# The row of node numbers behind the one-hot matrices S of a two-layer graph network is read from PSUM in place of SBUF

## The chip, the cores and the metric

The kernel runs on one core of one Trainium2 chip. The metric is the device time of one execution in microseconds (us); lower is better. Three executions of the kernel before took 4866.17, 4845.2 and 4842.87 us, so the median is 4845.2 us. The execution that the profiler recorded, from which every row below is taken, took 4875.24 us.

## The reference, cut to what matters

A graph has N = 12,500 nodes with C = 128 features each and E = 200,000 edges, sorted by their destination. Each edge has one of R = 10 types, the place of the largest of ten of its 42 attributes. A layer takes, for every node and type, the mean of the features of the edges' sources, multiplies each mean with the type's 128x128 matrix, sums over the types, and adds the node's own features times a root matrix and a bias:

```python
def _rgcn_layer(x, src, dst, edge_type, w_rel, root, bias):
    seg = dst * NUM_REL + edge_type
    sums = jax.ops.segment_sum(x[src], seg, num_segments=N * NUM_REL)
    cnt = jax.ops.segment_sum(jnp.ones(seg.shape, x.dtype), seg, num_segments=N * NUM_REL)
    mean = (sums / jnp.maximum(cnt, 1.0)[:, None]).reshape(N, NUM_REL, -1)
    return jnp.einsum('nrd,rdo->no', mean, w_rel) + x @ root + bias

edge_type = jnp.argmax(msg[:, 16:-16], axis=1)
h = jax.nn.relu(_rgcn_layer(x, src, dst, edge_type, w_rel1, root1, b1))
out = _layernorm(x + _rgcn_layer(h, src, dst, edge_type, w_rel2, root2, b2))
```

## The kernel before, in words

The edges are cut into tiles of 128; eight tiles are an oct, and half an oct is a quad. The nodes are cut into 98 blocks of 128. The main loop takes steps s = 0 to 97, each with the octs 2s and 2s+1 and one block of nodes; seven steps are a lap (PER = 7), and the same loop runs for layer 0 and then for layer 1. The buffers of octs (rows, S, idx_s, hit) have seven slots. Layer 0 ends at about 2467 us of the span, and layer 1 begins at about 2485 us. The five engines run their own programs and wait for each other by semaphores:

- POOL (GpSimd) gathers. `gather` (lines 1304 to 1307) starts one indirect DMA that brings 128 rows of the node table, one for each edge of a tile, into `rows`. Each oct has eight of them, and waits for its indices (`idx_ready`, line 1327). POOL does nothing else in the loop.
- ACT (ScalarE) gives out these indices. `next_indices` (from line 1468) waits until TensorE has finished an oct (`agg_ready`) and then copies the indices of the oct seven later into the same slot (line 1466). So POOL may run seven octs ahead and no further. ACT also takes the products of TensorE out of PSUM, in order (`take_block`, line 1495 on), and does the ReLU.
- DVE (VectorE) makes for each oct the matrix S: for each of the 8 tiles, 128 edges by 140 columns, a one where the column's number is that of the edge's (node, type) place. This is `make_S` (line 1815): a comparison of the row of column numbers `iota_c`, which lies in SBUF, with `comb_t`, also in SBUF. In layer 0 DVE also finds the edge types (`make_types`, `take_types`), makes the smaller one-hots (`make_hits`, lines 1809 and 1811) and counts (line 1836). In both layers it adds TensorE's sums from PSUM onto the ring of node sums (line 1863), and adds up the products of a block (`add_up`, line 1899).
- PE (TensorE) multiplies the rows with S into the four banks `ps_agg` (`aggregate`, lines 1585 to 1605; it waits for `S_ready`, for the rows, and for banks that DVE has emptied), and multiplies the finished means with the weights into `ps_y` (`transform`, lines 1611 to 1627). A step of PE is: in layer 0 `turn_types(s + 2)`, then `aggregate` of oct 2s, `transform` of block s - 2, and `aggregate` of oct 2s+1.
- SP (SyncE) starts the plain loads and stores.

PSUM has eight banks: four `ps_agg`, three `ps_y`, and `ps_misc`. In layer 0 `turn_types` (lines 1560 to 1566) is the only user of `ps_misc` in the loop: it writes the edge types of a step, turned, into columns 0 to 15, and DVE's `take_types` (line 1798 on) reads them. At the end of layer 0 some counts go through columns 300 to 309.

DVE's step is: the fold of the ring (once in a lap), `take_types(s + 2)`, then for each of the two halves `make_hits`, `make_S` for an oct of the next step, and `add_oct` for an oct of this step; between the halves come the reciprocals, `make_types(s + 3)` and `add_up(s - 3)`. In layer 1 the parts for types, hits and counts fall away.

Of the kernel before, what the change touches and what calls it, by code (L numbers as in the profile page):

```python
# [19 lines left out]
GT = 8  # L20
# [1064 lines left out]
TCOL = TWIN * R  # L1085
# [18 lines left out]
def gnn_kernel(nc, x, src, dst, edge_attr, w_rel1, root1, b1, w_rel2, root2, b2, out, table1, table2,  # L1104
# [5 lines left out]
    with ctx:  # L1110
        def sb(name, shape, dt=F32):
            return ctx.enter_context(nc.sbuf_tensor(name, shape, dt))

        def ps(name):
            return ctx.enter_context(nc.psum_tensor(name, [P, 512], F32))

        def sem(name):
            return ctx.enter_context(nc.semaphore(name))
# [31 lines left out]
        S_ready = sem("S_ready")  # L1150
# [34 lines left out]
        iota_c = sb("iota_c", [P, TCOL])  # L1185
# [8 lines left out]
        S = sb("S", [P, PER, GT, TCOL])  # L1194
# [57 lines left out]
        ps_agg = [ps(f"ps_agg{q}") for q in range(4)]  # L1252
        ps_y = [ps(f"ps_y{k}") for k in range(3)]
        ps_misc = ps("ps_misc")
        tp_bank = [*ps_y, ps_misc]

        htab = table2[0:N, :]
# [22 lines left out]
        def bc1(ap, n, w):  # L1280
            return ap.rearrange("p (u w) -> p u w", u=1).to_broadcast([P, n, w])
# [255 lines left out]
        def _(pe):  # L1537
# [21 lines left out]
            with pe.If(fast > 0):  # L1559
                def turn_types(s):  # L1560

                    pe.wait_ge(typ_ready, s + 1)
                    for h in range(2):
                        ins = t_.matmul(ps_misc[:, h * GT:(h + 1) * GT], lhsT=typ_a[:, h, :], rhs=pick[:, :],  # L1564
                                        start=True, stop=True)
                    ins.then_inc(typ_turned, 1)

                def offsets(g):
                    _, off = nc.values_load_multi_w_load_instructions(
                        off_i[0:1, bass.ds(g * GT, GT)], engines=(PE_,), min_val=0, max_val=OFFMAX,  # L1570
                        skip_runtime_bounds_check_because=IN_RANGE)
                    return off

                def turn_counts(bank, at, k):
                    return t_.matmul(bank[:, at:at + R], lhsT=cnt_ring[:, k * P:(k + 1) * P], rhs=fourth[:, :],
                                     start=True, stop=True)

                def count(bank, sl, h):

                    t_.matmul(bank[:, CCOL:RCOL],  # L1580
                              lhsT=hit_typ[:, sl, 4 * h:4 * h + 4, :].rearrange("p c r -> p (c r)"),
                              rhs=hit[:, sl, 4 * h:4 * h + 4, :].rearrange("p c w -> p (c w)"),
                              start=True, stop=True)

                def aggregate(l, i, o, off, last, rc=None):
                    g = i * (2 * PER) + (l * OCTS + o)
                    pe.wait_ge(S_ready, g + 1)
                    pe.wait_ge(rows_in[o % PER], rows_there(l, i, o, last))
                    for h in range(2):
                        bank = ps_agg[o % 2 * 2 + h]  # L1590
                        pe.wait_ge(agg_taken, g * 2 + (h + 1))
                        if l == 0:
                            if h == 0:
                                pe.wait_ge(hit_ready, g + 1)
                            count(bank, o % PER, h)
                            if h == 0 and rc is not None:
                                pe.wait_ge(agg_taken, rc[1] + 4)
                                turn_counts(bank, RCOL, rc[0])
                        t_.matmul(bank[:, 0:QCOL], lhsT=zero_b[:, 0:P], rhs=zero_b[:, 0:QCOL],  # L1599
                                  start=True, stop=False)  # L1600
                        for c in range(4):
                            j = 4 * h + c
                            ins = t_.matmul(bank[:, bass.ds(off[j] * R, TCOL)], lhsT=rows[:, o % PER, j, :],  # L1603
                                            rhs=S[:, o % PER, j, :], start=False, stop=(c == 3))
                        ins.then_inc(agg_ready, 1)

                def turn_x(k, there):
                    pe.wait_ge(x_loaded[k], there)
                    return t_.transpose(ps_y[2][:, 3 * C:4 * C], x_in[:, k, :], ident[:, :])

                def transform(l, b, k, quads, there=None):
                    bb = b + l * NBLOCK
                    pe.wait_ge(agg_taken, quads + (l * QUADS + 4))
                    for q in range(3):
                        pe.wait_ge(y_taken, bb * 3 + (q + 1))
                        if q == 2 and isinstance(b, int) and b == 0:
                            pe.wait_ge(xt_taken, l + 1)
                        if q == 2 and there is not None:
                            turn_x((k + 1) % PER, there)
                        for c in range(min(4, R - 4 * q)):  # L1620
                            r = 4 * q + c
                            ins = t_.matmul(ps_y[q][:, c * C:(c + 1) * C], lhsT=ring[:, r, k * P:(k + 1) * P],  # L1622
                                            rhs=wall[l][:, r, :], start=True, stop=True)
                        if q == 2:
                            ins = t_.matmul(ps_y[q][:, 2 * C:3 * C], lhsT=xt_s[:, :], rhs=root[l][:, :],  # L1625
                                            start=True, stop=True)
                        ins.then_inc(y_ready, 1)

                for l in range(2):
                    if l == 0:  # L1630
                        turn_types(0)
                        pe.wait_ge(typ_taken, 1)
                        turn_types(1)
                    else:
                        pe.wait_ge(rc_done, NBLOCK)
                        pe.wait_ge(y_taken, NBLOCK * 3 + 3)
                    turn_x(0, l * (LAPS * 16) + 16).then_inc(xt_ready, 1)
                    pe.wait_ge(weights_in[l], 32)
                    for i, first, last in laps(pe):
                        for k in range(PER):  # L1640
                            s = i * PER + k
                            behind = not (first and k < 2)
                            if l == 0 and not (last and k >= PER - 2):
                                pe.wait_ge(typ_taken, s + 2)
                                turn_types(s + 2)
                            if k == 2 and not first:
                                pe.wait_ge(fold_done, i + l * (LAPS - 1))
                            off = offsets(i * (2 * PER) + 2 * k)
                            aggregate(l, i, 2 * k, off, last, ((k - 2) % PER, s * 4 - 2) if behind else None)
                            if behind:  # L1650
                                transform(l, s - 2, (k - 2) % PER, s * 4 - 2,
                                          (i if k > 0 else i - 1) * 16 + (l * LAPS * 16 + 16))
                            off = offsets(i * (2 * PER) + 2 * k + 1)
                            aggregate(l, i, 2 * k + 1, off, last)
                    for b in (NBLOCK - 2, NBLOCK - 1):
                        if l == 0:
                            pe.wait_ge(agg_taken, QUADS + 4)
                            if b == NBLOCK - 1:
                                pe.wait_ge(rc_done, b)
                            turn_counts(ps_misc, 300, b % PER).then_inc(rc_turned, 1)  # L1660
                        transform(l, b, b % PER, QUADS, (l + 1) * LAPS * 16 if b < NBLOCK - 1 else None)

        @blk.vector
        def _(dve):
            v_ = nc.vector
            steps = [0]

            def link(ins):

                steps[0] += 1  # L1670
                ins.then_inc(own, 1)
                dve.wait_ge(own, steps[0])
# [83 lines left out]
            for c in range(1, 4):  # L1756
# [3 lines left out]
            link(v_.tensor_scalar(spread[:, :, :], bc(iota_c[:, 0:16], 16, GT), pm[:, 0:1], -1.0, ALU.is_equal,  # L1760
                                  ALU.mult))

            fast = dve.value_load(flag_i[0:1, 0:1], min_val=0, max_val=1)
            with dve.If(fast < 1):

# [5 lines left out]
            with dve.If(fast > 0):  # L1771
# [41 lines left out]
                                     ).then_inc(hit_ready, 1)  # L1813

                def make_S(g, sl):
                    v_.tensor_tensor(S[:, sl, :, :], bc1(iota_c[:, :], GT, TCOL),  # L1816
                                     bc(comb_t[:, bass.ds(g * GT, GT)], GT, TCOL), ALU.is_equal).then_inc(S_ready, 1)

                def places(g):
# [108 lines left out]
                for l in range(2):  # L1928
# [3 lines left out]
                    for i, first, last in laps(dve):  # L1932
                        for k in range(PER):
                            s = i * PER + k
# [70 lines left out]
```

## Time and profile before

| what | value |
|---|---|
| median of three executions | 4845.2 us |
| profiled execution | 4875.24 us |
| its span, from the first to the last instruction | 4873.6 us |
| mean granted TensorE clock | 0.673 |
| POOL busy | 3145.0 us, 65% |
| PE busy | 2373.3 us, 49% |
| DVE busy | 2275.3 us, 47% |
| ACT busy | 950.3 us, 19% |

How to read it: "busy" is the time in which an engine executes an instruction that does work; waits, register and branch instructions don't count. The time that an engine stands idle before an instruction is put down to what released it: "ACT idx_s L1466" means that the copy of indices on ACT, line 1466, came last; "issue" means that the engine waited for nothing that the profile shows; "remote" is a wait whose source the profile does not name. The chain of waits is followed back from the last instruction to whatever released each step.

In the rows, L1305 is line 1305 of the kernel, and "S<-iota_c,comb_t 128x1120 f32" an instruction that writes S from iota_c and comb_t, 128 partitions by 1120 elements. A row of a window of time gives its start and end, its length, then busy time and number of instructions of what is asked for (one line's, or one engine after another: PE, weight loads of PE, DVE, ACT, POOL), then the granted TensorE clock as a share of full speed, the busy share of the DMA engines, and the GB/s that they moved.

### The profile page before, as it was taken

Reading aid. Unit: us, or ns where it says so; the run is one execution under the profiler, and the core shown is the slowest. Engines: PE = TensorE matmul, PEld = TensorE weight load, DVE = VectorE, ACT = ScalarE, POOL = GpSimd, SP = SyncE. Lnnn points to the kernel's source line nnn. Section 1 sums busy time; section 2 is a strip of 40 time slices with the busy share of each in tenths; the row PEclk is TensorE's granted clock in tenths of the full one; section 3 lists DMA queues with packets and bytes.
Section 4 is the critical chain, followed back from the end, with each engine's and each line's share of the span. In section 5 each row is a group of like instructions: output and inputs, shape, how many; then the busy total and the mean of one; then the engine's idle time right before and its main releaser. Section 6 shows DMA issues by size and latency. Waiting matters only on the chain.

```text
span 4873.6 us, 55995 instructions
## 1 busy us (share of the span) xinstructions
PE 2373.3 (49%) x12375; PEld 2074.7 (43%) x12376; DVE 2275.3 (47%) x5257; ACT 950.3 (19%) x3133; POOL 3145.0 (65%) x3140
## 2 busy tenths in 40 slices
PE   2454455544454445444533544445455454554555
PEld 2344444444444444444533444444344443443445
DVE  5555555555555555555632433333343343433435
ACT  0111111111211111111211211212121121111213
POOL 7666666665665666666646666666666666666663
PEclk8666666666666666676665666666676666666667
DMA  4222222222222222222111111111111111111111
GB/s 100 60 63 60 64 62 63 62 62 60 59 63 59 62 62 60 63 63 59 48 38 47 54 51 52 52 52 52 53 51 52 50 53 53 50 53 52 52 52 37
DMA packets 206602, 275.41 MB, mean 57 GB/s; under 512 B 62732, under 2 KB 156428, under 8 KB 206444
## 3 DMA queue, kind: packets, MB, share of 16 engines
q0 software_dynamic: 100032, 205.07, 14.7%
q1 hardware_dynamic: 101534, 67.96, 4.8%
q10 hardware_dynamic: 4878, 0.86, 0.1%
q14 instruction: 130, 1.06, 0.1%
q8 instruction: 28, 0.46, 0.0%
HBM read 260.85 MB, written 12.80 MB: 56 GB/s over the span
## 4 chain that ended last, share of the span: by engine, by line
another core or an unknown queue 26%; issue 14%; DVE 12%; PE 7%; DVEq 5%; ACT 1%; ACTq 0%
DVE z_s L1899 4%; PE ps_agg L1603 4%; DVE ring L1863 3%; PE ps_y L1622 2%; DVE S L1816 2%; DVE cnt_ring L1836 1%; DVEq L1820 1%; ACT prod L1504 1%; DVEq L1836 1%; PE ps_agg L1599 1%; DVEq L1826 1%; DVEq L1857 0%; DVEq L1863 0%; DVEq L1856 0%
## 5 line engine op out<-in xcount | busy, mean ns | idle before, releaser
L1305 POOL DMA_INDIRECT rows<-table,idx_s x1563 | 1568.4, 1003 | 827.4 <-issue 476.4
L1305 POOL DMA_INDIRECT rows<-in_x_dram,idx_s x1507 | 1510.6, 1002 | 825.2 <-issue 450.9
L1603 PE MATMUL ps_agg<-S,rows 128*128 128x140 f32 x6272 | 1351.7, 352 | 835.3 <-issue 829.5
L1603 PEld LDWEIGHTS ps_agg<-S,rows 128*128 128x128 f32 x6272 | 1216.5, 249 | 985.2 <-issue 964.1
L1863 DVE TENSOR_TENSOR ring<-ps_agg,ring 128x440 f32 x784 | 483.2, 616 | 1525.6 <-remote 1357.3
L1622 PE MATMUL ps_y<-wall,ring 128*128 128x128 f32 x3920 | 742.8, 345 | 834.9 <-issue 526.4
L1622 PEld LDWEIGHTS ps_y<-wall,ring 128*128 128x128 f32 x3920 | 678.2, 255 | 900.5 <-issue 561.1
L1836 DVE TENSOR_TENSOR cnt_ring<-ps_agg,cnt_ring 10x14 f32 x1568 | 264.3, 169 | 725.7 <-remote 362.5
L1899 DVE TENSOR_REDUCE z_s<-prod 128x128 f32<-128x1536 f32 (+1 forms) x196 | 562.7, 2871 | 21.6 <-issue 15.3
L1466 ACT COPY idx_s<-idx_t 128x8 uint32 (+1 forms) x385 | 84.3, 219 | 2461.8 <-remote 2235.6
L1504 ACT ACTIVATE prod<-ps_y,rc_s 128x128 f32<-128x128 f32 x1960 | 527.7, 391 | 6.2
L1816 DVE TENSOR_TENSOR S<-iota_c,comb_t 128x1120 f32<-128x1120 f32 x392 | 517.6, 1320 | 21.0 <-issue 19.2
L1599 PE MATMUL ps_agg<-zero_b 128*128 128x440 bf16 x784 | 343.9, 439 | 157.6 <-issue 135.1
L1511 ACT COPY ring<-zero_f 128x1280 f32<-128x1280 f32 x196 | 265.3, 1354 | 0.0
L1489 ACT ACTIVATE h_s<-z_s 128x128 f32<-128x128 f32 x98 | 30.4, 310 | 981.6 <-issue 509.3
L1564 PE MATMUL ps_misc<-pick,typ_a 128*128 128x8 bf16 x196 | 21.0, 175 | 342.0 <-DVE typ_a L1794 185.6
L1599 PEld LDWEIGHTS ps_agg<-zero_b 128*128 128x128 bf16 x784 | 103.2, 132 | 197.8 <-issue 173.2
L1564 PEld LDWEIGHTS ps_misc<-pick,typ_a 128*128 128x128 bf16 x196 | 13.5, 105 | 364.6 <-issue 188.1
L1580 PE MATMUL ps_agg<-hit,hit_typ 128*128 128x56 bf16 x392 | 83.0, 212 | 132.8 <-issue 127.6
L1625 PE MATMUL ps_y<-root,xt_s 128*128 128x128 f32 x392 | 99.7, 327 | 96.0 <-issue 94.8
L1625 PEld LDWEIGHTS ps_y<-root,xt_s 128*128 128x128 f32 x392 | 78.1, 236 | 100.3 <-issue 100.3
L1493 ACT ACTIVATE std<-mv,eps 128x1 f32<-128x1 f32 x98 | 28.9, 295 | 411.4 <-DVE mv L1906 222.5
(114 smaller groups left out, 1044.6 us busy)
## 6 DMA issues: line engine op xcount, KB each, us to landing
attr<-in_edge_attr_dram SPq DMA_DIRECT2D x97, 336.0 KB
rows<-table,idx_s POOLq DMA_INDIRECT x1563
rows<-in_x_dram,idx_s POOLq DMA_INDIRECT x1507
x_in<-in_x_dram SPq DMA_DIRECT2D x97, 64.0 KB
table<-h_s SPq DMA_DIRECT2D x97, 64.0 KB
x_in<-table SPq DMA_DIRECT2D x97, 64.0 KB
prod<-in_x_dram SPq DMA_DIRECT2D x97, 64.0 KB
out_dram<-o_s SPq DMA_DIRECT2D x97, 64.0 KB
```

Of the source, the lines that this page charges most:

```text
L1305: pool.indirect_dma_start(out=rows[:, slot, j, :], out_offset=None, in_=(x, htab)[l][:, :], in_offset=bass.IndirectOffsetOnAxis(ap=at, axi ...
L1466: a_.copy(idx_s[:, slot, :], idx_t[:, bass.ds(col * GT, GT)]).then_inc(idx_ready, 1)
L1504: ins = a_.activation(prod[:, 2 + r, :], ps_y[q][:, c * C:(c + 1) * C], ACT.Copy, scale=rc_s[:, r:r + 1])
L1511: a_.copy(ring[:, :, at * P:(at + 1) * P], zero_f[:, 0:1].rearrange("p (a u) -> p a u", a=1) .to_broadcast([P, R, P])).then_inc(ring_zeroe ...
L1599: t_.matmul(bank[:, 0:QCOL], lhsT=zero_b[:, 0:P], rhs=zero_b[:, 0:QCOL], start=True, stop=False)
L1603: ins = t_.matmul(bank[:, bass.ds(off[j] * R, TCOL)], lhsT=rows[:, o % PER, j, :], rhs=S[:, o % PER, j, :], start=False, stop=(c == 3))
L1622: ins = t_.matmul(ps_y[q][:, c * C:(c + 1) * C], lhsT=ring[:, r, k * P:(k + 1) * P], rhs=wall[l][:, r, :], start=True, stop=True)
L1625: ins = t_.matmul(ps_y[q][:, 2 * C:3 * C], lhsT=xt_s[:, :], rhs=root[l][:, :], start=True, stop=True)
L1816: v_.tensor_tensor(S[:, sl, :, :], bc1(iota_c[:, :], GT, TCOL), bc(comb_t[:, bass.ds(g * GT, GT)], GT, TCOL), ALU.is_equal).then_inc(S_rea ...
L1836: ins = v_.tensor_tensor(win, bank[32 * c:32 * c + R, at:at + TWIN], win, ALU.add)
L1863: v_.tensor_tensor(win, bank[:, 0:QCOL].rearrange("p (n r) -> p r n", r=R), win, ALU.add).then_inc(agg_taken, 1)
L1899: v_.tensor_reduce(out=z_s[:, :], in_=prod[:, lo:hi, :].rearrange("p r o -> p o r"), op=ALU.add, axis=AX.X).then_inc(red_done, 1)
```

## The change

A second copy of the row of column numbers, called `iota_p`, is put into columns 320 to 459 of the PSUM bank `ps_misc`; DVE copies it there once, in the setup. `make_S` reads this copy in place of `iota_c`. PE, before it writes the bank in `turn_types(s + 2)`, waits in addition until S of oct 2s+1 is made (`S_ready` at 2s + 2). That wait stands in layer 0 only, in steps 0 to 95. No instruction changes its place on any engine.

```diff
         ps_misc = ps("ps_misc")
+        iota_p = ps_misc[:, 320:320 + TCOL]
         tp_bank = [*ps_y, ps_misc]
...
                             if l == 0 and not (last and k >= PER - 2):
                                 pe.wait_ge(typ_taken, s + 2)
+                                pe.wait_ge(S_ready, s * 2 + 2)
                                 turn_types(s + 2)
...
+            link(v_.tensor_copy(iota_p, iota_c[:, :]))
+
             fast = dve.value_load(flag_i[0:1, 0:1], min_val=0, max_val=1)
...
                 def make_S(g, sl):
-                    v_.tensor_tensor(S[:, sl, :, :], bc1(iota_c[:, :], GT, TCOL),
+                    v_.tensor_tensor(S[:, sl, :, :], bc1(iota_p, GT, TCOL),
                                      bc(comb_t[:, bass.ds(g * GT, GT)], GT, TCOL), ALU.is_equal).then_inc(S_ready, 1)
```

## Rows read from the trace of the kernel before

**Rows 1.** The page: busy time by engine; the chain's shares by engine.
```profile
PE 2373.3 (49%) x12375; PEld 2074.7 (43%) x12376; DVE 2275.3 (47%) x5257; ACT 950.3 (19%) x3133; POOL 3145.0 (65%) x3140
...
another core or an unknown queue 26%; issue 14%; DVE 12%; PE 7%; DVEq 5%; ACT 1%; ACTq 0%
```

**Rows 2.** Groups by form, whole span: count, busy us, mean ns; idle before, releasers.
```profile
L1305 POOL DMA_INDIRECT rows<-table,idx_s x1563 | 1568.4, 1003 | 827.4 <-issue 476.4 <-ACT idx_s L1466 291.8 <-DMA table<-h_s 59.1
L1305 POOL DMA_INDIRECT rows<-in_x_dram,idx_s x1507 | 1510.6, 1002 | 825.2 <-issue 450.9 <-ACT idx_s L1466 374.3
```

**Rows 3.** Line 1305: duration in ns, min/median/max.
```profile
L1305 POOL DMA_INDIRECT rows<-in_x_dram,idx_s x1507: 942/947/2223, 95.1 to 2424.7; - x189
```

**Rows 4.** Timeline, POOL and DVE: start us, us, instruction, idle before.
```profile
1009.75 1.32 DVE L1816 TENSOR_TENSOR S<-iota_c,comb_t 128x1120 f32<-128x1120 f32 x1
1009.82 2.07 POOL L1305 DMA_INDIRECT rows<-in_x_dram,idx_s  x1 [0.30 <-issue]
...
1013.40 0.62 DVE L1863 TENSOR_TENSOR ring<-ps_agg,ring 128x440 f32 x1
1013.44 0.95 POOL L1305 DMA_INDIRECT rows<-in_x_dram,idx_s  x1 [0.31 <-issue]
```

**Rows 5.** Stretches from restart to restart of POOL, layer 0: length, line 1305's busy us.
```profile
383.30:407.80 24.50, 15.18 (x16) 0.71 0.22 63
...
781.38:805.72 24.34, 16.56 (x16) 0.64 0.22 63
```

**Rows 6.** The same in layer 1, 24 gathers each.
```profile
3680.10:3715.60 35.50, 23.45 (x24) 0.60 0.18 52
3643.50:3680.10 36.60, 23.72 (x24) 0.69 0.18 52
...
3235.85:3271.75 35.90, 25.07 (x24) 0.64 0.19 53
```

**Rows 7.** Busy us (instructions) of two stretches of 48 us, layer 0's end.
```profile
2340.00:2388.00 48.00, 26.71 (x137) 23.42 (x137) 28.89 (x88) 9.90 (x35) 33.18 (x33) 0.64 0.17 51
2419.00:2467.00 48.00, 27.71 (x211) 25.81 (x209) 43.27 (x117) 17.83 (x63) 6.06 (x6) 0.87 0.05 15
```

**Rows 8.** Timeline around step 32 of layer 0.
```profile
861.10 0.21 PE L1564 MATMUL ps_misc<-pick,typ_a 128*128 128x8 bf16 x2 [3.63 <-issue]
...
863.95 1.32 DVE L1816 TENSOR_TENSOR S<-iota_c,comb_t 128x1120 f32<-128x1120 f32 x1
...
865.42 1.94 PE L1603 MATMUL ps_agg<-S,rows 128*128 128x140 f32 x8
...
871.95 0.27 PE L1625 MATMUL ps_y<-root,xt_s 128*128 128x128 f32 x1 [2.26 <-issue]
...
874.81 0.37 PE L1625 MATMUL ps_y<-root,xt_s 128*128 128x128 f32 x1 [2.59 <-issue]
...
877.66 0.20 PE L1580 MATMUL ps_agg<-hit,hit_typ 128*128 128x56 bf16 x1 [2.48 <-issue]
...
878.04 1.32 DVE L1816 TENSOR_TENSOR S<-iota_c,comb_t 128x1120 f32<-128x1120 f32 x1
878.06 0.20 ACT L1466 COPY idx_s<-idx_t 128x8 uint32 x1 [9.57 <-remote]
...
879.06 1.13 POOL L1305 DMA_INDIRECT rows<-in_x_dram,idx_s  x1 [4.22 <-ACT idx_s L1466]
```

**Rows 9.** Groups by form, DVE.
```profile
L1816 DVE TENSOR_TENSOR S<-iota_c,comb_t 128x1120 f32<-128x1120 f32 x392 | 517.6, 1320 | 21.0 <-issue 19.2 <-DVE ring L1874 1.8
L1863 DVE TENSOR_TENSOR ring<-ps_agg,ring 128x440 f32 x784 | 483.2, 616 | 1525.6 <-remote 1357.3 <-issue 72.1 <-PE ps_agg L1603 69.7
...
L1883 DVE COPY rc_s<-rc_all 128x10 f32 x168 | 31.8, 190 | 15.7 <-issue 15.7
...
L1871 DVE TENSOR_TENSOR ring<-ring 128x440 f32<-128x440 f32 x26 | 15.9, 611 | 0.0
...
L1802 DVE COPY typ_t<-ps_misc 128x16 f32 x84 | 14.3, 170 | 70.9 <-issue 66.8 <-remote 3.0 <-DVE ring L1874 1.1
```

## Prediction, on record before the changed kernel ran

> **What bounds the kernel now.** I read the page first: its busy line and its chain of waits [rows 1]. No engine is full; POOL is busiest with 65%. The chain, which follows the end of the span back to what released each step, shows DVE and PE, 14% "issue" and 26% of an unknown source, and no POOL at all. So the busiest engine is not seen to set the end. I then grouped line 1305, the gathers, by form [rows 2]: POOL's idle time before them is put down in good part to ACT's copy of indices, 374.3 us in layer 0 and 291.8 us in layer 1. POOL is thus held back by a buffer that comes free when PE has finished an oct.
>
> Next come the durations of one line [rows 3] and a timeline of two engines [rows 4], to find what the change could touch. The median gather takes 947 ns, the longest 2223 ns. In the timeline a gather that starts 0.07 us into `make_S` takes 2.07 us, so it ends 0.82 us after S, which is nearly a whole gather; one that starts beside the ring addition of line 1863, whose inputs are a PSUM bank and an SBUF tile, takes 0.95 us. So a gather is held while DVE compares two tiles of SBUF, and not while one of DVE's two inputs lies in PSUM. The change makes `make_S` of the second kind.
>
> What a shorter gather is worth is read from the loop, so I cut the trace into stretches from one restart of POOL to the next, in each layer [rows 5, 6], and compared stretches with little and much of that holding. Last I looked at the end of layer 0, where POOL has run out of work [rows 7], and at one step of the loop, for the added wait [rows 8]. The price of reading PSUM comes from the groups of DVE's instructions [rows 9].
>
> **The change, part by part.** *Gathers.* What goes is the holding: in layer 1 1568.4 us of 1563 gathers less 1563 x 0.947 = 88.2 us; in layer 0 1510.6 less 1507 x 0.947 = 83.5 us [rows 2, 3]. That is 172 us of POOL's busy time. How much of it reaches the end? In layer 0, a stretch of 16 gathers with 15.18 us of gathering lasts 24.50 us, and one with 16.56 us lasts 24.34 us [rows 5]: 1.4 us more of holding, and the same period. So I count layer 0 at nothing; what covers it is the wait for ACT's indices, which grows as the burst shrinks. In layer 1 a stretch with 23.45 us lasts 35.50 and one with 25.07 us lasts 35.90: 0.40 of 1.62, a quarter; but one with 23.72 us lasts 36.60 [rows 6], which speaks for nothing. I take the quarter, 22 us. Ends: 0 and 172 us.
>
> What holds the period, if not the gathers? With POOL at work, DVE gets through 88 instructions and PE through 137 in 48 us; with POOL out of work, 117 and 211 in the same time, and the clock is 0.87 in place of 0.64 [rows 7]. Something in the burst slows the other engines' flow of instructions, most of it shown as "issue" idle (before four pieces of one step on PE 3.63, 2.26, 2.59 and 2.48 us [rows 8]). If this goes with the number of gathers and the data that they bring, which stay, the period stays. That it goes with the time of the burst is rival A.
>
> *The comparison itself.* The trace has no S from PSUM. The nearest rows are the ring addition with one input in PSUM, 616 ns, and the same shape with both in SBUF, 611 ns: +5 ns [rows 9]. From the other side, a 128x16 copy out of PSUM takes 170 ns and a 128x10 copy out of SBUF 190 ns: -20 ns [rows 9]. With 392 comparisons [rows 9] that is +2 us or -8 us. I take +2, from operations of the same kind and size; it is paid where DVE has work to do. The Trainium skill, "VectorE: DVE Perf Modes", section "The TRN2 errata — SBUF-src ops pay a fixed extra latency per instruction", gives a fixed cost of 58 cycles for an operation from SBUF and 120 from PSUM; 62 cycles at the 0.96 GHz it names would be an estimated 65 ns for each comparison, 25 us in all, and the sum below would come out 23 us higher. The ring additions do not agree: 5 ns apart.
>
> *The copy in the setup.* Once, 128x140; bounded below by nothing and above by the 1.32 us of an S eight times as wide [rows 4]. I take 0.3 us.
>
> *The wait on PE.* It stands ahead of `turn_types` in 96 steps of layer 0. In step 32, PE started that at 861.10, and the S it would wait for now ended at 863.95 + 1.32 = 865.27 [rows 8]: 4.17 us late. Behind it on PE are `aggregate` of oct 2s, `transform` and `aggregate` of oct 2s+1; DVE waits for the types and for the banks, ACT for the finished octs. If the whole step moved, it would be 96 x 4.17 = 400 us, the upper end. Is there cover? After the oct's matmuls, which end at 867.36 and would end near 871.5, PE has idle times of 2.26, 2.59 and 2.48 us before its next three pieces, 7.3 us together, in which it waits for no result [rows 8]. If the instructions behind a waiting one keep arriving meanwhile, these gaps swallow the 4.17 us, and the piece at 877.66 starts on time. DVE needs the sums of oct 2s only after its next S, 878.04 + 1.32 = 879.36. ACT's indices at 878.06 and POOL's restart at 879.06 also lie after the gaps. The lower end is nothing: a wait can't make PE earlier, and what it spares DVE or POOL I have no row for. Between 0 and 400 the rows are nearer to 0, since the gaps are larger than the delay; I charge 10 us, a tenth of a microsecond a step, for steps with smaller gaps. If the cover fails, that is rival B.
>
> *Sum*, on the profiled execution's own time: 4875.24 - 22 + 2 + 0.3 + 10 = 4865.5 us. That execution was 30.0 us above the median of the runs, so I predict 4835 us (0.2% less). With 0.5%, 24 us, as what a measurement of this kernel can tell from no change, "same" is 4821 to 4869 us.
>
> **The rivals.** *A: the holding pays in full.* If the length of a burst sets how long PE and DVE are slowed, each microsecond off a gather comes off the step. For it: the slowing is there with POOL's bursts and gone without them [rows 7], and a quarter is seen in layer 1 [rows 6]. Against: layer 0's stretches don't follow the holding [rows 5]. Layer 1 alone gives 4845 - 88 = 4757 us, both layers 4845 - 172 = 4673 us. The Trainium skill, "GPSIMD Engine Reference", section "1. Specifications", says that GpSimd's SBUF interfaces are shared with VectorE and contend with its instructions of two SBUF inputs. The trace agrees, with 2.07 us beside S and 0.95 us beside the ring addition [rows 4]; by that rule the 172 us leave POOL, and whether they leave the step it doesn't tell.
>
> *B: the added wait becomes the path of layer 0; slower.* If PE's gaps are a spacing that each instruction needs after the one before, and not room, the delay runs through `transform` and the second `aggregate` to ACT's indices and POOL's restart, and each step is late. In full: 4845 + 400 = 5245 us; with a quarter of it left over, 4945 us; it decides from 24 us on, that is 0.25 us a step. For it: the gaps are called "issue", and nothing in the profile says that they close behind a wait. Against: the indices come 12.8 us after the S in question [rows 8]. I take 4938 us for it, about 1 us a step.
>
> *C: the change does not do what it says*: gathers stay held beside an S from PSUM. Then 4845 + 12 = 4857 us. Against: the ring addition [rows 4].
>
> **How the numbers follow.** Forecast 0.40, with its own range 4815 to 4860; A 0.27, because the loop's bound is not seen and 172 us leave the busiest engine; B 0.28, because a wait of 4 us is put on PE in every step of a layer; C 0.05. Faster is A, 0.27; slower is B, 0.28; the same is the forecast and C, 0.45. The range goes down to 4750, with layer 1's full 88 us, and up to 4940, with a quarter of B; what is left out, both layers in full and more than a quarter of the wait, is about 0.2.
>
> **What would show it.** Gathers: the mean of line 1305 falls from 1003 ns to about 947 in both layers, and POOL's idle time before ACT's indices grows by about as much; if the period of a stretch falls below 24 us or 35 us, A is right. S: 1.32 us as before; at 1.39 the page's fixed cost holds. The wait: `turn_types` starts right behind S, and the idle times after the first oct shrink; if instead ACT's indices and POOL's restart come later and layer 0 ends well after 2467 us, B is right. If gathers beside S still take up to 2.2 us, C is right. The prediction fails most easily at the claim that gaps called "issue" absorb a delay.

## The result, and the profile after

The changed kernel took 4870.36 us (median of 25 runs, 4861.31 to 4878.17), the kernel before 4852.02 us (25 runs, 4838.18 to 4877.16). The ratio is 1.0035 with a 95% interval of 1.0024 to 1.0046: 17 us slower, where 4835 us and no measurable change, if anything faster, had been forecast. The time lies in the range given, but the change goes the other way, by more than its uncertainty. The execution of before that was profiled (4875.24 us) was one of its slowest, and that of the changed kernel took 4872.7 us, so the spans of the two traces don't show the difference. The rates inside them do.

First the page of the changed kernel, the two lines that answer to [rows 1]:

```profile
PE 2343.9 (48%) x12375; PEld 2109.2 (43%) x12376; DVE 2276.1 (47%) x5258; ACT 946.9 (19%) x3133; POOL 2964.2 (61%) x3140
...
another core or an unknown queue 28%; issue 20%; DVE 16%; DVEq 10%; ACT 4%; PE 4%; ACTq 0%
```

POOL is 181 us less busy (3145.0 before), and still not in the chain. Next its groups by form, and the S of DVE (count, busy us, mean ns; idle before and releasers), which answer to [rows 2] and [rows 9]; line numbers are up to four higher than before:

```profile
L1306 POOL DMA_INDIRECT rows<-table,idx_s x1563 | 1474.7, 943 | 939.3 <-issue 453.6 <-ACT idx_s L1467 421.9 <-DMA table<-h_s 63.8
L1306 POOL DMA_INDIRECT rows<-in_x_dram,idx_s x1507 | 1425.4, 946 | 890.6 <-issue 458.5 <-ACT idx_s L1467 432.1
...
L1820 DVE TENSOR_TENSOR S<-ps_misc,comb_t 128x1120 f32<-128x1120 f32 x392 | 517.1, 1319 | 38.2 <-issue 36.4 <-DVE ring L1878 1.8
```

The gathers cost what was forecast, 943 and 946 ns in place of 1003 and 1002, and S costs what it did (1319 ns, before 1320). All that POOL saved went into waiting for ACT's indices: 421.9 + 432.1 us, where it was 291.8 + 374.3. One line for layer 1, with minimum, median and maximum in ns, says the same of single gathers. [rows 3] shows this line for layer 0; here it is for layer 1, before and then after:

```profile
L1305 POOL DMA_INDIRECT rows<-table,idx_s x1563: 942/947/2115, 2485.7 to 4821.4; - x196
L1306 POOL DMA_INDIRECT rows<-table,idx_s x1563: 938/944/961, 2468.9 to 4818.2; - x196
```

Now the stretches from one restart of POOL to the next in layer 1. A restart is the first gather of an oct before which POOL stood idle for 1.5 us or more; the gathers from one restart to the next are a burst. (Length, busy time of line 1306 and number, clock, DMA share, GB/s, as in [rows 6]:)

```profile
3574.20:3598.49 24.29, 15.10 (x16) 0.64 0.18 51
3598.49:3622.72 24.23, 15.10 (x17) 0.64 0.18 51
3622.72:3646.82 24.10, 15.09 (x16) 0.64 0.18 52
3646.82:3671.10 24.28, 15.09 (x17) 0.64 0.18 51
```

Here is the surprise (x17 is a gather on the edge of the window). Layer 1 no longer goes in bursts of 24 gathers, but in bursts of 16, and these four repeat to within 0.2 us. Over the whole layer the kernel before has 12 bursts of 16 and 50 of 24; the changed one 88 of 16 and 3 of 24. A burst of 24 has a mean period of 35.98 us, 1.499 us a gather; in the changed kernel a burst of 16 comes to 1.512 us a gather. Over the 1408 gathers of the 88 bursts that is 18 us. The price goes with the length and not with where S is read from: the kernel before's own 12 bursts of 16 have a median of 24.17 us, those of the changed kernel 24.18 us (three of the 12, of 22.7 to 22.8 us, are each followed by a burst of 8); the medians for 24 gathers are 35.90 and 35.94 us (the latter of three bursts only). From the first ring addition to the last, layer 1 took 2351 us before and 2366 us after.

### The profile page after: what moved, and what is told of

Its sections match the earlier page's. It is cut to its first block, busy times and chain, and to the rows that moved or that the text cites. A ratio compares the mean times of both kernels' runs of the same rounds, so it can differ in the third digit from the quotient of the medians.

```text
span 4871.0 us, 56081 instructions
## 1 busy us (share of the span) xinstructions
PE 2343.9 (48%) x12375; PEld 2109.2 (43%) x12376; DVE 2276.1 (47%) x5258; ACT 946.9 (19%) x3133; POOL 2964.2 (61%) x3140
## 4 chain that ended last, share of the span: by engine, by line
another core or an unknown queue 28%; issue 20%; DVE 16%; DVEq 10%; ACT 4%; PE 4%; ACTq 0%
DVE ring L1867 3%; DVE S L1820 3%; DVE z_s L1903 3%; ACT prod L1505 3%; DVE cnt_ring L1840 3%; DVEq L1840 2%; PE ps_agg L1604 2%; DVEq L1824 2%; DVEq L1830 2%; ACT ring L1512 1%; PE ps_y L1623 1%; DVEq L1861 1%; DVEq L1867 1%; DVEq L1860 1%
## 5 line engine op out<-in xcount | busy, mean ns | idle before, releaser
L1306 POOL DMA_INDIRECT rows<-table,idx_s x1563 | 1474.7, 943 | 939.3 <-issue 453.6
L1306 POOL DMA_INDIRECT rows<-in_x_dram,idx_s x1507 | 1425.4, 946 | 890.6 <-issue 458.5
L1604 PEld LDWEIGHTS ps_agg<-S,rows 128*128 128x128 f32 x6272 | 1244.9, 256 | 1046.6 <-issue 1027.4
L1623 PE MATMUL ps_y<-wall,ring 128*128 128x128 f32 x3920 | 725.0, 346 | 536.6 <-issue 267.6
L1903 DVE TENSOR_REDUCE z_s<-prod 128x128 f32<-128x1536 f32 (+1 forms) x196 | 562.2, 2868 | 15.6 <-issue 9.4
L1820 DVE TENSOR_TENSOR S<-ps_misc,comb_t 128x1120 f32<-128x1120 f32 x392 | 517.1, 1319 | 38.2 <-issue 36.4
L1581 PEld LDWEIGHTS ps_agg<-hit,hit_typ 128*128 128x128 bf16 x392 | 51.5, 131 | 125.4 <-issue 110.1
```

The source lines that it names most:

```text
L1306: pool.indirect_dma_start(out=rows[:, slot, j, :], out_offset=None, in_=(x, htab)[l][:, :], in_offset=bass.IndirectOffsetOnAxis(ap=at, axi ...
L1581: t_.matmul(bank[:, CCOL:RCOL], lhsT=hit_typ[:, sl, 4 * h:4 * h + 4, :].rearrange("p c r -> p (c r)"), rhs=hit[:, sl, 4 * h:4 * h + 4, :]. ...
L1820: v_.tensor_tensor(S[:, sl, :, :], bc1(iota_p, GT, TCOL), bc(comb_t[:, bass.ds(g * GT, GT)], GT, TCOL), ALU.is_equal).then_inc(S_ready, 1)
L1903: v_.tensor_reduce(out=z_s[:, :], in_=prod[:, lo:hi, :].rearrange("p r o -> p o r"), op=ALU.add, axis=AX.X).then_inc(red_done, 1)
```

## The experiments

Each was timed beside the kernel before on the same chip. That kernel's median was 4852 us in the result and 4830 to 4836 us here, so ratios are compared, and lengths of layer 1 only within one set: the first four, the next four, and the last three each ran together. The edits are shown against the changed kernel unless the text says otherwise, cut to the lines that matter.

**One part of the change at a time.** S from PSUM in layer 1 only:

```diff
-                                pe.wait_ge(S_ready, s * 2 + 2)
...
-                    v_.tensor_tensor(S[:, sl, :, :], bc1(iota_p, GT, TCOL),
+                    row = iota_p if l == 1 else iota_c[:, :]
+                    v_.tensor_tensor(S[:, sl, :, :], bc1(row, GT, TCOL),
```

> S from PSUM in layer 1 only; layer 0 and PE as before, no added wait. Theory R (rhythm): POOL's unheld gathers run dry sooner, so its bursts in layer 1 fall from 24 gathers to 16 and the pause between bursts is paid more often: layer 1 (first to last ring addition) goes from 2351 us to about 2365, a ratio to the kernel before of 1.003. Theory W (the added wait of layer 0 costs it all): layer 1 stays at about 2351, ratio 0.999 to 1.001.

Measured: ratio 1.0048 (1.0026 to 1.0071). In layer 1 88 bursts of 16 and 3 of 24.

S from PSUM in layer 0 only, with the wait:

```diff
+                    row = iota_p if l == 0 else iota_c[:, :]
```

> S from PSUM in layer 0 only, with the added wait on PE. R: layer 0 as before or some us shorter, since it runs in bursts of 16 either way, and layer 1 keeps its bursts of 24: ratio 0.996 to 1.000. W: all the loss is here, ratio 1.0035.

Measured: 0.9976 (0.9956 to 0.9996), layer 1 again with 11 bursts of 16, 45 of 24 and 6 of 32. The kernel before plus the wait alone:

```diff
                                 pe.wait_ge(typ_taken, s + 2)
+                                pe.wait_ge(S_ready, s * 2 + 2)
                                 turn_types(s + 2)
```

> The added wait on PE in layer 0 alone; S is read from SBUF everywhere. R: ratio 0.999 to 1.001, the gaps of PE swallow the wait. W: 1.003 to 1.004, about 0.2 us for each of the 96 steps.

Measured: 0.998 (0.9958 to 1.0002), 0.001 under the range of theory R, whose 0.999 to 1.001 lies in the interval in part. The three together settle the place: the loss comes with S from PSUM in layer 1, where the change adds no wait (in the traces of this set layer 1 takes 2354 us there, and 2338 and 2337 us in the other two); the wait costs nothing that can be measured; with layer 0 alone from PSUM the kernel becomes some 0.24% shorter. A gain of 0.24% and a loss of 0.48% give 0.24%, which agrees with the 0.35% of the whole change within the intervals. Theory W is refuted. Whether layer 0's gain comes from the gathers or from the wait is not told apart by 0.9976 and 0.998.

**Bursts of 24 by force.** If the bursts' length is the cause, restoring it should help. This was the wrong way to restore it:

```diff
-                            pool.wait_ge(idx_ready, i * (2 * PER) + (l * OCTS + o + 1 - PER))
+                            ready = min(o - o % 3 + 3, 2 * PER) if l in (1,) else o + 1
+                            pool.wait_ge(idx_ready, i * (2 * PER) + (l * OCTS + ready - PER))
```

> The changed kernel, where POOL in layer 1 waits ahead of every third oct of a lap until the indices of three octs are there (3, 3, 3, 3, 2), so that a burst has 24 gathers again. R: layer 1 falls by 14 to 30 us against the changed kernel, ratio to the kernel before 0.996 to 1.001. W: POOL only starts later, so 1.0035 or more.

Measured: 1.0345 (1.0305 to 1.0385), far outside what either theory said. The stretch of a typical burst, and then the group of layer 1's gathers:

```profile
3703.44:3742.95 39.51, 22.64 (x24) 0.62 0.18 46
```

```profile
L1306 POOL DMA_INDIRECT rows<-table,idx_s x1563 | 1475.0, 944 | 1078.9 <-ACT idx_s L1468 551.9 <-issue 463.3 <-DMA table<-h_s 63.7
```

24 gathers at a time, but 39.5 us apart and not 35.9: POOL now waits until the last of three octs' indices is there (551.9 us on ACT, 421.9 in the changed kernel). In the kernel before the third oct's indices come while POOL is already working. So a burst of 24 is no good in itself. What is missing in the changed kernel is a third oct that gets finished during the burst, and the theory had to say why.

**POOL slowed, after the burst's octs.** A memset of a scratch tile behind the eighth gather of each oct in layer 1, once and twice (`range(2)`), on the changed kernel; and once on the kernel before. (The added semaphore orders the memsets.)

```diff
                             for j in range(tiles_of(o, last)):
                                 gather(l, o % PER, j, idx_s[:, o % PER, j:j + 1])
+                            for n in range(1):
+                                if l == 1:
+                                    if not (first and o + n == 0):
+                                        pool.wait_ge(paused, i * (1 * 2 * PER) + (1 * o + n))
+                                        pool.sem_inc(held, 1)
+                                    g_.memset(pause[:], 0.0).then_inc(paused, 1)
```

> The changed kernel, with one more POOL instruction of about 0.45 us (a memset of a scratch tile) behind each oct's gathers in layer 1, which gives POOL back about the time that the gathers beside S had lost (88 us in the layer). Theory R (rhythm: unheld, a burst is over before the indices of the third oct come, so it has 16 gathers in place of 24): most bursts of layer 1 have 24 gathers again and layer 1 is 10 to 20 us shorter than with the change, though POOL does more; ratio to the kernel before 0.995 to 1.000. Theory P (reading PSUM itself makes layer 1 longer): as the changed kernel, 1.002 to 1.004, whatever the bursts. Theory L (POOL's time counts in part): 1.004 to 1.01.

> The same with two such instructions per oct, about 0.9 us. R: bursts of 24 and some of 32, layer 1 not longer than with the change, 0.995 to 1.003. P: 1.002 to 1.004. L: 1.01 or more.

> The kernel before, with the same one instruction behind each oct's gathers in layer 1, 88 us more of POOL. R: the third oct's indices still come in time, bursts of 24 or 32, 0.998 to 1.003. L: a quarter of 88 us, 22 us, 1.0045, or all of it, 1.018. P says nothing.

The two groups of memsets, once and twice per oct (count, busy us, mean ns):

```profile
L1340 POOL MEMSET pause<- 128x400 bf16 x196 | 88.4, 451 | 0.1
```

```profile
L1340 POOL MEMSET pause<- 128x400 bf16 x392 | 173.2, 442 | 31.1 <-issue 28.7 <-POOL pause L1340 2.4
```

Measured: once 1.0024 (1.0009 to 1.0039), twice 0.9994 (0.998 to 1.0008), on the kernel before 0.9991 (0.9975 to 1.0008). The first misses what the rhythm theory R said and lies in the range of theory P: 88 us of POOL's time given back, and still 86 bursts of 16. The second hits: with 173 us more of POOL work than the changed kernel it comes to 0.9994, where that one has 1.0035, and layer 1 takes 2340 us (once: 2360 us). This is the strongest single reading against theory P: S is read from PSUM in both layers there, and the loss is gone. What is missing is the kernel before with the double dose, which would show how much of this a slowed POOL gains by itself; the single dose gains it 0.0009, within its interval. The readings are also against theory L: these memsets on POOL make no kernel slower.

A half dose, every second oct of layer 1 from PSUM:

```diff
+                    row = iota_p if l == 0 or h == 0 else iota_c[:, :]
```

> The changed kernel, but in layer 1 only every second oct's S is read from PSUM. R: bursts of 16 and of 24 mixed, layer 1 between before and after, ratio 0.998 to 1.002. P: half of layer 1's loss, so the same range; the share of bursts of 24 is then no guide to the time of a lap, while under R laps are short where bursts of 24 stand.

Measured: 1.0016 (1.0 to 1.0032), 62 bursts of 16 and 20 of 24, layer 1 2349 us: in between in all three. It fits R, and P alone would have allowed it too.

**Where in the burst.** Why does the same 88 us, taken away from the gathers beside S, not come back as 88 us behind the octs? First, when the indices of the third oct come. These are the copies on ACT for the first, second and third oct of a burst of the kernel before, whose first gather starts at 3643.65 us, and of one of the changed kernel, at 3622.72 us:

```profile
3642.65 0.20 ACT L1466 COPY idx_s<-idx_t 128x8 uint32 x1 [14.84 <-remote]
3647.88 0.20 ACT L1466 COPY idx_s<-idx_t 128x8 uint32 x1
3652.09 0.29 ACT L1466 COPY idx_s<-idx_t 128x8 uint32 x1
```

```profile
3621.72 0.20 ACT L1467 COPY idx_s<-idx_t 128x8 uint32 x1 [15.88 <-remote]
3625.92 0.29 ACT L1467 COPY idx_s<-idx_t 128x8 uint32 x1
3645.82 0.20 ACT L1467 COPY idx_s<-idx_t 128x8 uint32 x1 [15.79 <-remote]
```

In the 88 bursts of 16 of the changed kernel the third copy is done 23.4 us after the restart (median; 23.0 to 24.1), 3.7 us after the second oct's last gather, which ends at 19.67 us. In the 50 bursts of 24 of the kernel before it is done at 15.6 us (median), and only in 4 of them later than 19.67 us. So it is not a matter of a microsecond at the end of the burst, as the doses of theory R suppose: the third oct gets finished well within the burst, or only after POOL has stopped.

Now two bursts, gather by gather (start us, duration us, idle before). The kernel before:

```profile
3643.65 0.95 POOL L1305 DMA_INDIRECT rows<-table,idx_s  x1 [4.69 <-ACT idx_s L1466]
3645.91 0.95 POOL L1305 DMA_INDIRECT rows<-table,idx_s  x1 [1.31 <-issue]
...
3648.41 1.28 POOL L1305 DMA_INDIRECT rows<-table,idx_s  x1 [0.30 <-issue]
...
3651.26 1.50 POOL L1305 DMA_INDIRECT rows<-table,idx_s  x1 [0.31 <-issue]
3653.06 0.95 POOL L1305 DMA_INDIRECT rows<-table,idx_s  x1 [0.30 <-issue]
```

And the changed kernel:

```profile
3622.72 0.94 POOL L1306 DMA_INDIRECT rows<-table,idx_s  x1 [4.56 <-ACT idx_s L1467]
...
3630.20 0.94 POOL L1306 DMA_INDIRECT rows<-table,idx_s  x1 [0.31 <-issue]
```

The last row of each is the seventh gather. It starts 9.41 us after the restart before, and 7.48 us after it in the changed kernel. Of the 1.9 us between them, a gap of 1.31 in place of 0.30 us before the second gather makes 1.0 us, and the holding of the fourth and sixth gather 0.33 + 0.55 us. The gap of 1.31 us is not from the change: both kernels have ten such bursts in the layer, and in the changed kernel nine of them have 16 gathers. Over the 50 bursts of 24 of the kernel before the seventh gather starts at 8.51 us (median), over the 88 of 16 of the changed kernel at 7.49 us. PE in the same two bursts (stretch, length, busy us and instructions, clock, DMA share, GB/s), first before, then after:

```profile
3643.65:3650.65 7.00, 6.53 (x44) 0.87 0.19 55
3650.65:3653.15 2.50, 2.49 (x22) 1.00 0.20 56
3653.15:3660.00 6.85, 2.91 (x15) 0.94 0.19 56
```

```profile
3622.72:3629.72 7.00, 6.57 (x37) 0.64 0.20 56
3629.72:3632.22 2.50, 1.87 (x16) 1.00 0.18 52
3632.22:3639.00 6.78, 1.52 (x4) 0.68 0.17 48
```

PE runs quickly, and then, once the seventh gather is on its way, hardly at all: 15 and 4 instructions in the last 6.8 us. Before, it gets 66 instructions done in the first 9.5 us; after, 53. The granted clock differs in this pair too (0.87 and 0.64 in the first stretch), but within the kernel before the clock does not go with the length of a burst: over the first 9 us the bursts of 16 have a median of 0.84, those of 24 one of 0.80 (the changed kernel's bursts of 16 have 0.73). Over all bursts of layer 1, with the slow flow taken to begin at the first PE instruction, 3 us or more after the restart, that at most five others follow within 3 us:

| kernel, bursts | median start of the slow flow after the restart | most often with gather number | PE instructions from 6 us before the restart until then (median) |
|---|---|---|---|
| before, 50 of 24 | 9.18 us | 7 (35 of 50) | 62 |
| changed, 88 of 16 | 8.14 us | 7 (63 of 88) | 50 |
| layer 1 from PSUM only, 88 of 16 | 8.29 us | 7 (55 of 88) | 50 |

This suggests that the slow flow goes with the number of gathers started and not with the time: a gather held early in the burst would put it off, PE would get a dozen instructions further, and the memset behind the eighth gather would come too late for that. Burst by burst the two are only loosely tied (the correlation of the onset with the seventh gather's start is 0.42 in the first row and 0.32 in the second). What the trace of the kernel before does show is the burst's length: of its bursts whose seventh gather starts 8 us or more after the restart, all 47 have 24 gathers or more; of the 17 others, 12 have 16. A late seventh gather is not enough, though: in the ten bursts of the changed kernel with the gap of 1.31 us it starts at 8.5 us, and nine of them have 16. The test is to put the memset behind the third gather:

```diff
                                 gather(l, o % PER, j, idx_s[:, o % PER, j:j + 1])
+                                for n in range(1 if j == 2 else 0):
+                                    ...
+                                        g_.memset(pause[:], 0.0).then_inc(paused, 1)
```

> The changed kernel with the one memset of 0.45 us per oct in layer 1 as in e5_after_pool_slowed, but behind the third gather of each oct and not behind the eighth. Theory O (the slow flow of instructions sets in when about 7 gathers of a burst have started; a gather held early in the burst puts that off, so PE gets far enough for a third oct): bursts of 24 return in good number, layer 1 falls below the 2360 us of e5, ratio 0.996 to 1.001. Theory T (only the total time of POOL in a burst counts): as e5, nearly all bursts of 16, 1.002 to 1.003.

> The same with two such memsets behind each third gather, 0.9 us. O: the onset about 1 us later, as in the kernel before (9.2 us after POOL's restart in place of 8.1), most bursts of 24, ratio 0.994 to 0.999. T: as e6_after_pool_slowed_twice, 0.998 to 1.001, bursts mixed.

> S from PSUM in layer 0 only, with the added wait, and in layer 1 (S from SBUF) the one memset behind the third gather. O: the onset is put off further than before, bursts of 24 and more, ratio 0.993 to 0.998. T: as e2_psum_layer0 or a little slower, 0.997 to 1.000.

Measured: once early 1.0022 (1.0004 to 1.004), twice early 0.9986 (0.9969 to 1.0003), and on the kernel with only layer 0 from PSUM 0.9962 (0.9944 to 0.9981). Stretches between restarts in layer 1, of the first and of the second:

```profile
3698.10:3722.25 24.15, 15.15 (x17) 0.64 0.20 52
3722.25:3758.77 36.52, 22.72 (x25) 0.64 0.19 50
```

```profile
3586.11:3633.86 47.75, 30.29 (x32) 0.61 0.20 52
3633.86:3682.22 48.36, 30.22 (x32) 0.61 0.20 53
```

The counts of bursts go the way of theory O: with the same dose, early in place of late, there are 58 of 16 and 21 of 24 (late: 86 and 4); with the double dose 3 of 16, 11 of 24 and, longer than expected, 35 of 32 (late: 30, 10 and 10, with 10 longer ones). The second one's slow flow starts 10.35 us after the restart in its bursts of 32; but in the first one's bursts of 16 it starts at 8.07 us, no later than without the pause. The times don't tell O from T: once early missed O's range by 0.001 and lies in that of theory T, twice early lies in both, and the third lies in O's alone, with an interval that reaches into T's. Set by set, bursts of 16 and layer 1's length in the profiled executions:

| set | kernel | bursts of 16 in layer 1 | layer 1, us | ratio |
|---|---|---|---|---|
| result | before | 12 | 2351 | 1 |
| result | changed | 88 | 2366 | 1.0035 |
| 1 | wait alone | 19 | 2337 | 0.998 |
| 1 | layer 0 from PSUM | 11 | 2338 | 0.9976 |
| 1 | layer 1 from PSUM | 88 | 2354 | 1.0048 |
| 2 | before, POOL slowed | 9 | 2336 | 0.9991 |
| 2 | changed, POOL slowed twice | 30 | 2340 | 0.9994 |
| 2 | changed, half of layer 1 | 62 | 2349 | 1.0016 |
| 2 | changed, POOL slowed once | 86 | 2360 | 1.0024 |
| 3 | layer 0 from PSUM, one early pause | 1 | 2325 | 0.9962 |
| 3 | changed, two early pauses | 3 | 2335 | 0.9986 |
| 3 | changed, one early pause | 58 | 2354 | 1.0022 |

Within each set, the more the layer is locked in bursts of 16, the longer it is, but for 1 us in set 1. (The forced bursts of 24, 2509 us, are another thing: a wait was added there.) The kernel with layer 0 from PSUM and one early pause beats both kernels, by 0.4% against the kernel before.

## Why the prediction was wrong, by its own steps

- **The gathers.** Right. 88.2 + 83.5 us of holding were to go (the median of 947 ns that both sums use stands in [rows 3] for layer 0; layer 1's is the same), and POOL's two groups lost 93.7 + 85.2 us. Rival C is out. That gathers beside an S from PSUM run free is shown by the longest of layer 1, 961 ns.
- **Layer 0, counted at nothing.** Off by little: some 0.24%, 12 us, was gained, of unsettled origin.
- **Layer 1, a quarter of 88.2 us as a gain.** This is the step that failed. Measured alone it is a loss of 0.48%, 23 us (0.26 to 0.71%). I set the ends at 0 and 172 us of gain and left out a loss, since I compared stretches of 24 gathers with each other and took their number as given. But the change altered that number. The rows as they stand don't give the price: the stretches of 16 are layer 0's, 1.52 to 1.53 us a gather [rows 5], and those of 24 layer 1's, 1.48 to 1.53 [rows 6]. It was in the same trace, in layer 1's own bursts of 16: 24.17 us, 1.511 a gather, against 35.90 us, 1.496 a gather, for 24 (medians). The question that was missing is which of the two a kernel with free gathers would settle into.
- **What holds the period.** Half right. I supposed that the slow flow of PE and DVE goes with the gathers, not with the length of the burst. That the onset lies most often at the seventh gather agrees, loosely. What was not seen is that a held gather is not only lost time on POOL: bursts whose early gathers are held are the longer ones, and cheaper by the gather. By this account that turns the sign.
- **S from PSUM, and the copy.** Right: 517.1 us for 392 comparisons, against 517.6 before. The copy took 0.31 us. The estimated 65 ns for each comparison by the Trainium skill, "VectorE: DVE Perf Modes", section "The TRN2 errata — SBUF-src ops pay a fixed extra latency per instruction", are not there: 1319 ns against 1320.
- **The wait.** Right in kind: it binds (before, PE started `turn_types` ahead of the end of the S in question in 89 of the 96 steps, and the median over all is 4.17 us ahead; now it starts behind it in all, in 90 within 0.2 us), and it costs nothing that can be measured (0.998, from 0.9958 to 1.0002; 10 us had been charged). Step 32 of the changed kernel answers to [rows 8]:

```profile
862.49 1.32 DVE L1820 TENSOR_TENSOR S<-ps_misc,comb_t 128x1120 f32<-128x1120 f32 x1
...
863.94 0.21 PE L1565 MATMUL ps_misc<-pick,typ_a 128*128 128x8 bf16 x2 [8.20 <-DVE S L1820]
...
874.72 0.27 PE L1623 MATMUL ps_y<-wall,ring 128*128 128x128 f32 x1 [2.33 <-issue]
876.17 0.40 PE L1626 MATMUL ps_y<-root,xt_s 128*128 128x128 f32 x2 [1.19 <-issue]
876.40 0.19 PE L1581 MATMUL ps_agg<-hit,hit_typ 128*128 128x56 bf16 x1
...
876.60 0.20 ACT L1467 COPY idx_s<-idx_t 128x8 uint32 x1 [9.57 <-remote]
877.61 0.96 POOL L1306 DMA_INDIRECT rows<-in_x_dram,idx_s  x1 [4.29 <-ACT idx_s L1467]
```

`turn_types` follows right behind S, whose end now releases it. Before, three gaps of 2.26, 2.59 and 2.48 us stood ahead of the two root products and the next oct; now the gaps from the transform to the next oct are 2.33 and 1.19 us, 3.5 us in place of 7.3. From `turn_types` to the copy of indices it is 12.66 us, where it was 16.96. The gaps called "issue" did close behind a wait, which was the claim said to fail most easily. Rival B, slower by the wait, had the sign of the result and the wrong place.

- **Rival A.** Out: the gathers of the busiest engine lost 179 us, and all of it became waiting.

## What to carry to other kernels

When a loop runs in bursts, the time per unit can depend on how long a burst is (here 1.512 us a gather in bursts of 16 and 1.499 in bursts of 24), so compare periods per unit between bursts of different length, and ask whether the change moves the loop from one length to another. An engine that is often idle can be too quick: here 0.9 us more work for POOL in each oct of layer 1 made the changed kernel faster. A stall that costs its engine time may be what lets another one finish first; before removing it, look at what the others do during it.

## What was not expected of the hardware, and what stays open

- The flow of instructions on PE falls, in layer 1, from 66 in 9.5 us to 15 in the next 6.85 us (and from 53 to 4 in the changed kernel), and in most bursts this begins when the seventh gather has started. What slows it there was not found. In layer 0 the onset does not sit at one number of gathers, so this reading holds for layer 1 alone.
- Why a third oct is finished in time after a dozen more PE instructions is argued from the counts, not shown: no run here changed PE's work in the quick phase by itself. Within one kernel the counts differ little: in the kernel before 58 instructions up to the onset in bursts of 16 and 62 in bursts of 24 (medians), and with POOL slowed twice 54 to 57 in bursts of 16, 24 and 32 alike. So it is shown that bursts get short when the early gathers run free and long again when POOL is held for long enough; by which step the held gather helps the third oct stays open.
- All ten profiled kernels that hold the copy of the row in PSUM end their first ring addition at 88 to 93 us of the span, the three without it at 79 to 84 us. The cause was not sought. It is no part of the result: the second ring addition starts at 95.53 us in the kernel before and at 95.27 us in the changed one.
